# Last two stages of a graph-network layer on turned table rows: squares per feature on ACT, scaling by a diagonal product on PE, results in place

**Profile.** The page is one execution under the profiler, slowest core; times in us unless marked ns, Lnnn a source line. Parts: engine busy times, 40 slices in busy tenths (PEclk is TensorE's granted clock), DMA queues, the critical chain, the costliest instruction groups (busy, mean ns, idle before and its releaser), DMA issues.

```text
span 1036.2 us, 14740 instructions
## 1 busy us (share of the span) xinstructions
PE 941.8 (91%) x4379; PEld 713.2 (69%) x4379; DVE 640.4 (62%) x1735; ACT 588.3 (57%) x1201; POOL 363.9 (35%) x356
## 2 busy tenths in 40 slices
PE   5899999999999999999999999996067799999985
PEld 4788888888888888887888888886044444444432
DVE  3354554555455545568777777674055689888766
ACT  3345445444553454438766766672078469888866
POOL 5653454436344534102566666565500000000000
PEclk9999999999999999999999999998589999999988
DMA  6639878678547755812777878765599459888986
GB/s 192 207 76 362 311 246 281 220 256 271 193 161 219 253 174 180 264 41 82 172 192 202 179 203 196 168 126 79 110 406 415 166 153 280 276 265 277 345 288 247
DMA packets 127404, 226.22 MB, mean 218 GB/s; under 512 B 11302, under 2 KB 88840, under 8 KB 127360
## 3 DMA queue, kind: packets, MB, share of 16 engines
q1 hardware_dynamic: 98256, 161.77, 48.0%
q0 software_dynamic: 23488, 38.42, 17.1%
q10 hardware_dynamic: 5616, 25.56, 5.9%
HBM read 135.93 MB, written 89.78 MB: 218 GB/s over the span
## 4 chain that ended last, share of the span: by engine, by line
PE 57%; DMA 19%; POOL 12%; issue 5%; DVE 4%; ACT 2%; SPq 0%; POOLq 0%; ACTq 0%; DVEq 0%
PE bank L830 30%; POOL node_table L435 11%; DMA node_table<-sums,cur 9%; PE bank L838 7%; PE bank L1199 7%; PE bank L814 6%; DMA res<-node_table 5%; PE bank L1204 5%; DMA xr<-in_x 3%; PE bank L1209 2%; POOL land L400 1%; DVE res L1237 1%; ACT ob L1088 1%; DMA g<-in_src 1%; DMA land<-in_x,cur 1%
## 5 line engine op out<-in xcount | busy, mean ns | idle before, releaser
L400 POOL DMA_INDIRECT land<-in_x,cur x196 | 189.2, 965 | 58.9 <-issue 52.1
L614 DVE TENSOR_TENSOR x_lo<-bank,x_hi 128x512 fp32r<-128x512 f32 (+1 forms) x150 | 101.8, 679 | 156.8 <-ACT x_hi L452 83.0
L435 POOL DMA_INDIRECT node_table<-sums,cur x98 | 160.9, 1642 | 103.3 <-DMA node_table<-sums,cur 59.7
L452 ACT ACTIVATE x_hi<-bank 128x512 fp32r<-128x512 f32 (+1 forms) x150 | 88.1, 588 | 151.1 <-PE bank L814 151.1
L830 PE MATMUL bank<-x_hi,w1m_hi 128*128 128x512 f32 (+1 forms) x300 | 124.4, 415 | 0.0
L830 PE MATMUL bank<-x_hi,w1h_hi 128*128 128x512 f32 (+1 forms) x300 | 122.2, 407 | 0.7 <-DVE x_lo L614 0.7
L830 PE MATMUL bank<-x_hi,w1m_lo 128*128 128x512 f32 (+1 forms) x300 | 116.9, 390 | 0.0
L830 PE MATMUL bank<-x_lo,w1m_hi 128*128 128x512 f32 (+1 forms) x300 | 116.5, 388 | 0.0
L830 PE MATMUL bank<-x_hi,w1h_lo 128*128 128x512 f32 (+1 forms) x300 | 116.2, 387 | 0.0
L830 PE MATMUL bank<-x_lo,w1h_hi 128*128 128x512 f32 (+1 forms) x300 | 115.8, 386 | 0.0
L1199 PE MATMUL bank<-xr,ident 128*128 128x512 f32 (+1 forms) x234 | 98.4, 559 | 7.7 <-DMA xr<-in_x 7.5
(11 more groups left out here) (154 smaller groups left out, 1982.4 us busy)
## 6 DMA issues: line engine op xcount, KB each, us to landing
res<-node_table SPq DMA_DIRECT2D x48, 640.0 KB, 7.7
node_table<-zero SPq DMA_DIRECT2D x25, 1024.0 KB, 11.6
xr<-in_x SPq DMA_DIRECT2D x39, 640.0 KB, 4.9
out_rows<-ob ACTq DMA_DIRECT2D x39, 640.0 KB, 5.7
x_turned<-x SPq DMA_DIRECT2D x22, 768.0 KB, 5.0
x<-x_turned SPq DMA_DIRECT2D x22, 768.0 KB, 4.3
land<-in_edge_attr SPq DMA_DIRECT2D x24, 512.0 KB
drow<-in_dst SPq DMA_DIRECT2D x48, 256.0 KB, 4.8
```

Source lines behind the costliest of these rows:

```text
L400: pool.indirect_dma_start(out=land[0:r, slot, kind, t, :], out_offset=None, in_=x, in_offset=bass.IndirectOffsetOnAxis(ap=cur[0:r, slot, k ...
L435: pool.indirect_dma_start(out=table, out_offset=bass.IndirectOffsetOnAxis(ap=cur2[0:r, g % 2, t:t + 1], axis=0), in_=sums[0:r, g % 2, t, : ...
L452: act.activation(x_hl[0][:, k, 0:n], bank[:, TURN + k % 2, 0:n], ACT.Copy).then_inc(hi_ready, 1)
L614: dve.tensor_tensor(x_hl[1][:, k, 0:n], bank[:, TURN + k % 2, 0:n], x_hl[0][:, k, 0:n].bitcast(F32), ALU.subtract).then_inc(lo_ready, 1)
```

**Old kernel.**

| | before |
|---|---|
| median time | 1034.62 us |
| profiled execution: time / span | 1037.89 us / 1036.2 us |
| PE busy | 941.8 us (91%), 4379 matmuls |
| DVE busy | 640.4 us (62%) |
| ACT busy | 588.3 us (57%) |
| POOL busy | 363.9 us (35%) |
| moved by DMA | 226.22 MB, mean 218 GB/s |

**Computes.**

```python
def _bn(h, gamma, beta):                     # statistics over the rows, per feature
    mu = jnp.mean(h, axis=0); var = jnp.var(h, axis=0)
    return (h - mu) * jax.lax.rsqrt(var + EPS) * gamma + beta

feat = jnp.concatenate([x[dst], x[src], edge_attr], axis=1)
h = silu(feat @ w_full1.T + b_full1) @ w_full2.T + b_full2
score = sigmoid(_bn(h, gamma_int, beta_int))
m = silu(feat @ w_n1.T + b_n1) @ w_n2.T + b_n2
out = segment_sum(score * m, dst, num_segments=N)
x = layernorm(x + relu(x + _bn(out, gamma_bn, beta_bn)), axis=-1)
```

**Change tried.**

- Squares stage: PE turns each chunk (ten 128x128 transposes), DVE copies the turned chunk back over the chunk's place in SBUF, ACT squares the turned chunk with features on partitions and sums along the free dimension (`accum_out`), one column per chunk and feature half. DVE's and PE's sums of squares are gone. The tail goes first.
- Coefficients are computed per partition (a feature on each partition); the mean is no longer spread by PE in the edge stage.
- Normalisation stage: scaling is a product on PE of the turned chunk (stationary) with a diagonal matrix (moving). PE adds x only for the first of five rows, DVE adds it for the other four in PSUM. Results are written over x, ACT normalises three of five rows in place and POOL two (DVE none). The tail goes last.
- 38 of 39 table chunks stay in SBUF, where x and the results come in as the turned chunks are used up. The last chunk is read again, and scaled on POOL.
- In both stages loops are written out.

```diff
-    RES = 30
-    STREAM = C - RES
+    RES = C - 1
 # ---- squares stage, PE, DVE, ACT
+                for s, c in enumerate(ORDER):                      # PE
+                    ...
+                    if s >= 2:
+                        pe.wait_ge(t_kept, s - 1)
+                    for i in range(rows(c) * MC):
+                        last = pe.transpose(three(s % 2)[:, i * n:(i + 1) * n], place(s)[:, i * P:(i + 1) * P], ident[0:n, 0:n])
+                    last.then_inc(t_turned, 1)
+                for s in range(C):                                 # DVE
+                    dve.wait_ge(t_turned, s + 1)
+                    w = rows(ORDER[s]) * MC * parts(ORDER[s])
+                    to = tail_turned[:, :] if ORDER[s] == C else place(s)
+                    dve.tensor_copy(to, three(s % 2)[:, 0:w]).then_inc(t_kept, 1)
+                for s, c in enumerate(ORDER):                      # ACT
+                    ...
+                    for h in range(MC):
+                        if s < C:
+                            if s > 0:
+                                act.wait_ge(t_squared, MC * (s - 1) + h + 1)
+                            to = unread[:, h * RJ * P:h * RJ * P + count * n]
+                        ...
+                        act.activation(to.rearrange("p (j n) -> p j n", n=n), v[:, h, :, :], ACT.Square,
+                                       accum_out=square_sum[:, h, s:s + 1]).then_inc(t_squared, 1)
-                    act.activation(ob[:, slot % R, :], summed(s, slot), ACT.Square).then_inc(sq_ready, 1)
-                    dve.tensor_tensor(acc2[:, :], acc2[:, :], ob[:, slot % R, 0:RD * F], ALU.add).then_inc(sq_summed, 1)
-                        last = pe.matmul(bank[:, SQ, 0:F], ones[:, :], ob[:, slot % R, row(j)], ...)
 # ---- loads of x
+                for c in range(1, C):
+                    if c == 1:
+                        sp.wait_ge(t_turned, C + 1)
+                    elif c < XT + 2:                               # XT = 5
+                        sp.wait_ge(z_ready, c - 2 + 1)
+                    elif c == XT + 2:
+                        sp.wait_ge(out_first[0], 16)
+                    else:
+                        sp.wait_ge(z_ready, c - 3 + 1)
+                    sp.dma_start(home_x(c), x_v[:, c, :]).then_inc(x_in[c % 4], 16)
 # ---- normalisation stage, PE
-                    for b, at, n in parts:
-                        pe.matmul(bank[:, b, 0:n], ident[:, :], xr[:, slot % R, at:at + n], start=True, stop=False)
-                    pe.wait_ge(t_scaled, c + 1)
-                    for b, at, n in parts:
-                        if at + n <= ZP:
-                            pe.matmul(bank[:, b, 0:n], ident[:, :], kept(c, slot, slice(at, at + n)), start=False, stop=False)
+                        for i in range(rows(c) * MC):
+                            h = i % MC
+                            pe.matmul(z[0:n, i * P:(i + 1) * P], turned_t[:, i * n:(i + 1) * n], diag[:, h * P:(h + 1) * P],
+                                      start=(i * P % 512 == 0), stop=False)
+                        pe.matmul(z[0:n, row(0)], ident[0:n, 0:n], xs[:, row(0)], start=False, stop=False)
 # ---- normalisation stage, DVE
-                    dve.tensor_tensor(t, t, n_scale[:, :].unsqueeze(1).to_broadcast([P, RJ, F]), ALU.mult).then_inc(t_scaled, 1)
-                    dve.tensor_tensor(rest, rest, z[:, ZP:W], ALU.add).then_inc(rest_ready, 1)
+                        w = slice(0, W) if c == LAST else slice(F, W)
+                        more = xr[:, 1, :] if c == LAST else xs
+                        dve.tensor_tensor(z[:, w], z[:, w], more[:, w], ALU.add).then_inc(x_added, 1)
+                        last = dve.scalar_tensor_tensor(out=xs[:, row(j)], in0=z[0:n, row(j)], scalar=0.0, in1=xs[:, row(j)],
+                                                        op0=ALU.max, op1=ALU.add, accum_out=row_sum[0:n, c % RT, j:j + 1])
 # ---- normalisation stage, ACT (NA: 4 -> 3) and POOL
-                        last = act.activation(ob[:, slot % R, row(j)], kept(c, slot, row(j)), ACT.Identity, ...)
+                        last = act.activation(y, y, ACT.Identity, bias=row_shift[0:n, c % RT, j:j + 1], scale=row_rstd[0:n, c % RT, j:j + 1])
+                    for j in range(NA, RJ):
+                        y = home_x(c)[:, row(j)]
+                        last = pool.tensor_scalar(y, y, row_rstd[:, c % RT, j:j + 1], row_shift[:, c % RT, j:j + 1], ALU.mult, ALU.add)
+                    last.then_inc(normed_pool, 1)
```

More of the change, by code:

```diff
@@ L780, in edges_dve @@
             dve.wait_ge(total_ready, 1)
-            for c in range(MC):
-                last = dve.tensor_scalar(spread[:, c, :], ident[:, :], total[:, c:c + 1], None, ALU.mult)
-            last.then_inc(spread_ready, 1)
+            dve.tensor_scalar(n_mean[:, :], total[:, :], 1.0 / N, None, ALU.mult).then_inc(mean_step, 1)
+            dve.wait_ge(mean_step, 1)
+            dve.tensor_tensor(n_mean_sq[:, :], n_mean[:, :], n_mean[:, :], ALU.mult).then_inc(mean_step, 1)
             low(G)
@@ L990, in gnn_program @@
             row_shift = sb("row_shift", [P, RT, RJ])
[L991 to L1005, removed]
+            n_gamma, n_beta = sb("n_gamma", [P, MC]), sb("n_beta", [P, MC])
+            n_var, n_drop, n_shift = sb("n_var", [P, MC]), sb("n_drop", [P, MC]), sb("n_shift", [P, MC])
+            square_sum = sb("square_sum", [P, MC, C + 1])
+            tail_turned = sb("tail_turned", [P, MC * NTAIL])
+            work = sb("work", [P, 3 * F])
+            diag, spread, tail_rows = (work[:, i * F:(i + 1) * F] for i in range(3))
+            unread = work[:, :].bitcast(mybir.dt.bfloat16)
+            shift_hl = sb("shift_hl", [64, F], F32R)
+            rest = sb("rest", [P, RES - RF, W])
+            LAST = C - 1
             table_v = table[0:NMAIN, :].rearrange("(p c j) f -> p c (j f)", p=P, c=C)
@@ L1068, in sums_sp @@
[L1068 to L1078, removed]
@@ L1131, in sums_pe @@
-            def sums_pe(pe):
-                def body(s, slot, turn):
-                    pe.wait_ge(sq_ready, s + 1)
-                    for j in range(RD, RJ):
-                        last = pe.matmul(bank[:, SQ, 0:F], ones[:, :], ob[:, slot % R, row(j)],
-                                         start=(is_first(s, 1) and j == RD), stop=False)
-                    last.then_inc(sq_cols, 1)
-                in_order(pe, body, [(0, STREAM), (STREAM, RES)], RT)
-                pe.wait_ge(tail_sq, 1)
-                pe.matmul(bank[:, SQ, 0:F], ones[0:NTAIL, :], tail_o[0:NTAIL, :], start=False, stop=False)
-                pe.wait_ge(sq_summed, C)
-                for j in range(RD):
-                    last = pe.matmul(bank[:, SQ, 0:F], ones[:, :], acc2[:, row(j)], start=False, stop=(j == RD - 1))
-                last.then_inc(cols_ready, 1)
@@ L1154, in gnn_program, with parts, rows, home_t @@
-            tail_var = sem("tail_var")
+            def parts(c):
+                return NTAIL if c == C else P
+            def rows(c):
+                return 1 if c == C else RJ
+            def home_t(c):
+                return first[:, c, :] if c < RF else rest[:, c - RF, :]
+            def home_x(c):
+                if c == C:
+                    return tail_rows[0:NTAIL, :]
+                if c < 2:
+                    return xr[:, c, :]
+                if c < XT + 2:
+                    return home_t(c - 2)
+                return xr[:, 0, :] if c == XT + 2 else home_t(c - 3)
@@ new lines, in gnn_program, with three, sums_of, moments @@
+            XT = 5
+            def three(i):
+                return bank[:, 3 * i:3 * i + 3, :].rearrange("p b n -> p (b n)")
+            def sums_of(c):
+                return three(c % 2)
+            def moments(c, i):
+                at = (c % RT) * 2 * RJ + i * RJ
+                return bank[0:parts(c), MB, at:at + rows(c)]
+            def small(t, c):
+                return t[0:parts(c), c % RT, 0:rows(c)]
+            MB, DB = 6, 7
+            TQ = 8
+            t_in = [sem(f"t_in{i}") for i in range(TQ)]
@@ new lines, in gnn_program @@
+            x_in = [sem(f"x_in{i}") for i in range(4)]
+            tail_t_in, tail_x_in, rows_in, t_again = sem("tail_t_in"), sem("tail_x_in"), sem("rows_in"), sem("t_again")
+            t_turned, t_kept, t_squared = sem("t_turned"), sem("t_kept"), sem("t_squared")
+            n_step, n_var_ready, n_std_ready = sem("n_step"), sem("n_var_ready"), sem("n_std_ready")
+            diag_ready, spread_ready, spread_turned, shift_ready = sem("diag_ready"), sem("spread_ready"), sem("spread_turned"), sem("shift_ready")
@@ L1180, in _ @@
-                chunks_in_order(sp, body)
-                sp.wait_ge(tail_ready, 1)
-                sp.dma_start(out[NMAIN:N, :], tail_o[0:NTAIL, :]).then_inc(tail_stored, 16)
-                sp.wait_ge(tail_stored, 16)
-                for i in range(R):
-                    sp.wait_ge(out_done[i], 16 * ((C - i + R - 1) // R))
```

(208 more changed lines are left out.)

276 lines of the change are left out of this document (59 added, 217 removed).

**Predicted.** Transfers were taken to bound the squares stage and PE the normalisation stage, at 4.84 us a chunk, moving to transfers after the change. Sum: 1034.6 - 21 (chunks) - 12 (rereads) - 4 (tail) + 5 (new costs) = 1003 us, range 985 to 1026.

**Effect.** Change in run time: -3.5%.

| | before | after |
|---|---|---|
| median time | 1035.53 us (4 runs, 1034.34 to 1039.86) | 998.88 us (4 runs, 994.24 to 1003.96) |
| profiled execution: time / span | 1037.89 / 1036.2 us | 994.24 / 992.5 us |
| PE busy | 941.8 us | 900.6 us, 5066 matmuls |
| DVE / ACT / POOL busy | 640.4 / 588.3 / 363.9 us | 622.2 / 579.9 / 409.2 us |
| moved by DMA | 226.22 MB | 220.89 MB |

The ratio of after to before is 0.9647, 95% interval [0.962, 0.9673]: 3.5% faster, 37 us by the medians. The two profiled executions lie 43.7 us apart in span, since the one of after was the fastest of its four and the one of before took 2.4 us more than its median; what follows from the two traces adds up to that 43.7.

A forecast was written before the change was run, and what follows sets the result against it.

The forecast's parts named there:

- The side and the total: Whole kernel: 1003 us, range 985 to 1026; faster by over 0.5% given 0.83, within 0.5% 0.07, slower 0.10.
- Chunk time: Normalisation stage: a chunk takes about 4.3 us instead of 4.84, bound moving to transfers; 21 us saved over 39 chunks.
- the upper bound: Normalisation stage, PE: twenty 128-column passes a chunk at most 0.15 us each, so 3.0 us.
- Rereads: Last 67 us of the normalisation stage: dropping eight of nine rereads of table rows gives back 12 us of PE idling.
- The tail's steps: Normalisation stage: the tail's steps no longer interrupt DVE early, saving 4 us.
- DVE 3.7 us and ACT 3.8 us a chunk: Normalisation stage: DVE swaps scaling for an add, needing about 3.7 us; ACT gives one row to POOL, about 3.8.
- Squares stage, no gain: Squares stage: transposes, copy and squares overlap with the 1.58 us chunk transfer; no gain, up to 5 us of loss.
- New costs: Against the savings, 5 us: longer coefficient chain, x loads leading by one chunk at first, tail at the very end.
- The longer chain of coefficients: Before the normalisation stage's products: a longer coefficient chain, one of three parts of the 5 us of costs.
- The lead of one chunk: Normalisation stage: x loads lead by only one chunk at first, one of three parts of the 5 us of costs.
- The way to the slower side: Normalisation stage: short passes expose weight loads, 0.27 us each; chunk 6.6 us, time near 1090 us; slower given 0.10.

**Why the prediction of 1003 us held, though every term of its sum was off.**

The main cause: PE's work on one chunk of the normalisation stage fell from 4.84 to 3.64 us, while DVE and ACT were brought down to about the same length. z is the sum in PSUM that PE hands to DVE. From the first chunk's z to the last's, 38 chunks took 197.3 us before and 144.8 us after, and 45.6 of these 52.5 us are 38 times the 1.20 us that PE saves on a chunk. Put back the other way, with PE adding all of x again, a chunk took 5.37 us and the kernel 1056.07 us, slower than the 1032.57 us of the kernel before on the same chip.

- **The side and the total.** Forecast 1003 us in 985 to 1026, measured 998.88 us. The forecast counted 21 us for the chunks, 12 for dropped rereads, 4 for the tail's steps on DVE and 5 of new costs; all four were off in size, and that the sum came within 4 us of the measured median is in part luck.
- **Chunk time, forecast 4.3 us: this step failed.** It said that the bound moves to the transfers, at 299 GB/s. Chunks took 3.81 us on average. The mixed stream of reads and stores ran at 358 GB/s; 299 was the rate of a stretch that also held drain and waits, a rate in use and not a limit. PE's twenty short passes took 2.43 us, 0.12 each, not the 3.0 of the upper bound. So the term was 45.6 us over 38 chunks in the profiled pair, where the sum had 21. With half of every store left out the kernel took 992.4 us, some 5 us less and within the interval's reach of no change: transfers are one of several limits that now lie together, and at 358 GB/s the 1.31 MB of a chunk take 3.66 us, as long as PE's work.
- **Rereads, forecast 12 us: too much.** In the kernel before, leaving out the second read of nine chunks gave 6.2 us (ratio 0.9938). The 12.2 us of idle PE time included 4.6 us after the last chunk's z. In the changed kernel eight more reads cost 10 to 13 us, of which 4 are DVE's wait for POOL's scaling of the last chunk, which came late by the same edit; that leaves some 6 to 9.
- **The tail's steps, forecast 4 us: nothing.** In the kernel before DVE did them from 842 to 855 us, and PE's chunks stayed back to back there: six of them, from the product that starts at 835.03 us to the one at 864.16, took 29.1 us, 4.86 each. With the rereads that makes 16 us forecast, where the profiled pair has 6.9 beside the shorter chunks.
- **DVE 3.7 us and ACT 3.8 us a chunk: close, and they mattered.** DVE was busy in 88.44 and ACT in 92.89 of 95 us, which is 3.5 and 3.7 us a chunk. With ACT normalising four rows instead of three, ACT alone made up the chain, 4.06 us a chunk, and the kernel took 1006.95 us. With PE's work cut in the kernel before and nothing else, DVE stopped the chunks at 4.2 us, loads of x behind the rereads held some of the last nine, and the kernel took 1021.05 us.
- **Squares stage, no gain: right.** It moved 405 GB/s after and 415 before, and from its first read to the first product of the normalisation stage it took 72.9 us after and 73.2 before.
- **New costs, forecast 5 us: too little, and with one wrong part.** They are 8.9 us in the profiled pair: 4.5 before the first z, 4.4 after the last. The longer chain of coefficients, which the forecast named, cost nothing up to the first product: from the landing of the last table chunk to that product it took 9.8 us after and 10.0 before. Of the 4.5 us, 1.2 were there when the last table chunk landed, and 3.5 came behind the first product. The first twenty passes took 3.84 us instead of 2.43, after PE had stood idle for 5.4 us; the stretch from 820 to 860 us has a granted clock of 0.96, so part of it ran at the lower of the two levels, 1.2 GHz. And the shift for all rows is spread by PE and DVE only after these passes, 2.2 us. The 4.4 us after the last z are made up of the last chunk's 1.51 us add, ACT's three rows and the tail behind it; what each cost wasn't taken apart. The lead of one chunk cost little: two of these loads landed 3.90 us after their issue and one 5.15, against a chunk of 3.64, and all of PE's idle time from the first z to the last is 6.0 us.
- **The way to the slower side did not happen.** It had each short pass cost 0.27 us, with its weight load exposed. The passes came at 0.12 us, though a load's record is 192 ns long: loads overlap the products before them. The Trainium skill, page "TensorE: Matmul & The Clock Gate", section "Back-to-back issue gap", says the same of a stream of load and product pairs: the spacing is set by both, pipelined. The trace agrees that they are pipelined. At 128 columns the page's figure is about 81 ns a matmul; these float32 products took 243 ns each, as two passes of 122 ns, and the measured time is what counts here.

Why the total held in spite of this: in the profiled pair the shorter chunks gave 25 us more than forecast, rereads and tail 9 less, and the new costs were 4 larger. Together that is 44 us saved against a forecast of 32; the medians say 37. What stays open is the spread of the kernel after, 10 us over four runs against 5.5 before; only its fastest run has a trace. Part of it may lie before the first z: this came at 832.56 us there, and at 833.9 to 836.8 in the four variants of the changed kernel that were run, whose first twenty passes took 4.49 to 4.61 us.

**What to carry to other kernels.**

When several engines lie within some ten per cent of each other, shorten all of them or expect little: PE's cut alone gave 12 to 15 us, the whole change 37, and one row back on ACT took 8 to 10 away. Take the limit of the transfers from a stretch in which nothing else holds them, not from the average of a stretch that waits, and end the window for idle time at the last useful product. When a trial adds work to price it, look whether the edit also delays something at the end. A load that is in the chain for 7.5 us has not stopped an engine that long: set it against the work done meanwhile.

**What the runs showed of the hardware.**

- Ten float32 products of 128 columns, recorded as twenty passes with a weight load each, ran in 2.43 us, or 0.122 us a pass, beside 192 ns for one weight load's record: short products hide most of their loads.
- After PE had stood idle for 3 to 5 us its next products ran slower, in stretches with a granted clock below 1: six passes took 4.64 us instead of 2.35 in the kernel before, and twenty took 3.84 instead of 2.43 after. So a wait of PE can cost more than its length.
- Reads and stores together ran at 358 GB/s, and at 372 with eight more reads of 640 KB, while reads alone ran at 405 to 417 GB/s. The Trainium skill, page "DMA: Bandwidth & Descriptors", section "Bandwidth", gives 425 GB/s for a 16 MB read on a single core, and the squares stage's reads of 640 KB, 25 MB in all, come close to that.
- POOL normalised a 256-column row in 558 ns, where DVE took 409 ns for the same operation in the kernel before. POOL's rows fell for the most part beside DVE's 1024-column add. That took 1.23 us with POOL beside it and the same for the first two chunks, when POOL had nothing to do, so no slowing of DVE by POOL shows.
